# One pre-norm block on 8 cores: order of the second norm, and who lowers and masks the projections of two head groups

### What is the reference?

```python
x = x + 0.5 * ffn(layernorm(x))
x = x + attention(layernorm(x))
x = x + 0.5 * ffn(layernorm(x))

def ffn(x):
    t = x @ W_in + b_in
    probs = softmax(t @ W_gate + b_gate)
    topv, topi = top_k(probs, 2); topv = topv / sum(topv)
    mid = relu(einsum('nd,edh->neh', t, W1) + b1)
    moe = sum over e of route[:, e] * (mid[:, e] @ W2[e] + b2[e])   # route: topv at topi, else 0
    return moe @ W_out + b_out

def attention(x):
    scores = (q @ k.T) * rel_emb[clip(|i - j|, 0, 16)]     # causal: -inf above the diagonal
    return softmax(scores / sqrt(8)) @ v @ Wo + bo
```

### Which lines change?

The norm of the last four tiles stands directly behind the last addition on VectorE, ahead of the three projections behind the feed-forward. For group 3 (the fourth), the odd keys and both queries are made in banks 0 to 2: ScalarE rounds them, TensorE adds the low rows with a product by a diagonal matrix (low_rows, made by ScalarE in the feed-forward), and ScalarE copies the bank out; VectorE takes no part. The even-key masks of group 2 go from GpSimd to ScalarE, two during stage 1 and two during stage 2. Two even-key projections instead of one come behind the first maxima on VectorE.

```diff
@@ -160,6 +160,8 @@
         msk, m2 = sb("msk", [P, P]), sb("m2", [P, P])
         vaug = sb("vaug", [P, TILES, HEADS, 32])
         QF, QB = sb("QF", [P, GROUPS, CHUNK], BF16), sb("QB", [P, GROUPS, CHUNK], BF16)
+        ip_hi = mid_lo[:, 0, 0:3, :]
+        low_rows = sb("low_rows", [P, 2, P], BF16)
         PBUF = 3
         pr_hi = sb("pr_hi", [P, PBUF, CHUNK], BF16)
 
@@ -499,7 +501,10 @@
                         attn_pe_project(pe, 2 * (e - 5) + 1)
             down(CH - 1, EXPERTS - 1)
             if n == 1:
-                for i in BEHIND:
+                attn_pe_project(pe, BEHIND[0])
+                for k in range(len(IN_PLACE)):
+                    attn_pe_project_in_place(pe, k)
+                for i in BEHIND[1:]:
                     attn_pe_project(pe, i)
 
         def act_ffn_transposed(act, n, c):
@@ -582,7 +587,10 @@
                             attn_act_project(act, 2 * (e - 5))
                             attn_act_project(act, 2 * (e - 5) + 1)
             if n == 1:
-                for i in BEHIND:
+                attn_act_project(act, BEHIND[0])
+                for k in range(len(IN_PLACE)):
+                    attn_act_hi_in_place(act, k)
+                for i in BEHIND[1:]:
                     attn_act_project(act, i)
 
         def dve_ffn_hidden(dve, n, c):
@@ -767,9 +775,6 @@
                     if (n, c) == (1, 1) and e >= 5:
                         attn_dve_project(dve, 2 * (e - 5) + 1)
             add(CH - 1, EXPERTS - 1)
-            if n == 1:
-                for i in BEHIND:
-                    attn_dve_project(dve, i)
 
         def ffn_pool(pool, n):
 
@@ -825,6 +830,8 @@
 
             if step == 0:
                 act.wait_ge(s_p2, 16)
+                act.activation(low_rows[:, 0, :], ident, ACT.Identity, scale=c1[:, K1["qlo"]])
+                act.activation(low_rows[:, 1, :], ident, ACT.Identity, scale=c1[:, K1["klo"]])
                 act.activation(sq_far[:], rel[:, CLIP:CLIP + 1], ACT.Identity, scale=SCALE).then_inc(s_scale, 1)
                 act.activation(wq_sc[:, 1, :], wq, ACT.Identity, scale=SCALE)
                 act.wait_ge(s_scale, 1)
@@ -850,15 +857,16 @@
 
         FAR, NEAR, KEY_EVEN, KEY_ODD = range(4)
         PROJ = []
-        for g in range(GROUPS):
+        LOWERED = GROUPS - 1
+        for g in range(LOWERED):
             PROJ += [(KEY_ODD, g), (FAR, g), (NEAR, g)]
+        EVEN = len(PROJ)
         PROJ += [(KEY_EVEN, g) for g in range(GROUPS)]
-        EVEN = 3 * GROUPS
-        LATE = EVEN + 3
-        BEHIND, BESIDE = range(6, 9), range(9, EVEN)
+        LATE = EVEN + 2
+        BEHIND = range(6, EVEN)
         KEYS = [i for i, (what, _) in enumerate(PROJ) if what in (KEY_EVEN, KEY_ODD)]
 
-        PROJ_BANKS = (7, 6, 7, 6, 7, 6, 7, 4, 5, 7, 4, 5, 7, 4, 6, 5)
+        PROJ_BANKS = (7, 6, 7, 6, 7, 6, 7, 4, 5, 7, 4, 6, 5)
 
         def proj_bank(i):
             return PROJ_BANKS[i]
@@ -899,6 +907,31 @@
             pe.matmul(bank[b], wa_hi[:, w, g, :], t_lo[:, cols], start=False, stop=True).then_inc(a["pr_full"], 1)
             reader[b] = (a["pr_done"], i + 1)
 
+        IN_PLACE = ((KEY_ODD, 2), (FAR, 0), (NEAR, 1))
+
+        def attn_pe_project_in_place(pe, k):
+            w = IN_PLACE[k][1]
+            pe.matmul(bank[k], wa_hi[:, w, LOWERED, :], t_hi[:, 0:CHUNK], start=True, stop=False)
+            pe.matmul(bank[k], wa_lo[:, w, LOWERED, :], t_hi[:, 0:CHUNK], start=False, stop=False)
+            pe.matmul(bank[k], wa_hi[:, w, LOWERED, :], t_lo[:, 0:CHUNK], start=False,
+                      stop=True).then_inc(a["ip_full"], 1)
+
+        def attn_act_hi_in_place(act, k):
+            act.wait_ge(a["ip_full"], k + 1)
+            bias = c1[:, K1["kbias" if IN_PLACE[k][0] == KEY_ODD else "qbias"]]
+            act.activation(ip_hi[:, k, :], bank[k], ACT.Identity, bias=bias).then_inc(a["ip_hi"], 1)
+
+        def attn_pe_lower_in_place(pe, k):
+            pe.wait_ge(a["ip_hi"], k + 1)
+            rows = low_rows[:, int(IN_PLACE[k][0] == KEY_ODD), :]
+            pe.matmul(bank[k], rows, ip_hi[:, k, :], start=False, stop=True,
+                      skip_group_check=True).then_inc(a["ip_low"], 1)
+
+        def attn_act_in_place(act, k):
+            act.wait_ge(a["ip_low"], k + 1)
+            dst = (Kfull[0], QF, QB)[k][:, LOWERED, :]
+            act.activation(dst, bank[k], ACT.Identity).then_inc(a["ip_done"], 1)
+
         def attn_act_project(act, i):
             act.wait_ge(a["pr_full"], i + 1)
             if i >= PBUF:
@@ -944,19 +975,29 @@
             pool.wait_ge(a["pr_done"], i + 1)
             for j in range(first, last):
                 head = c1[:, K1["head"].start + j:K1["head"].start + j + 1]
-                ins = pool.tensor_tensor(key_place(i, j), keys_full(i).rearrange("p (s k) -> p s k", k=P),
+                ins = pool.tensor_tensor(key_place(*PROJ[i], j), keys_full(i).rearrange("p (s k) -> p s k", k=P),
                                          head.unsqueeze(2).to_broadcast([P, QS, P]), ALU.mult)
             if last == 4:
                 ins.then_inc(a["k_ready"], 1)
 
-        def attn_act_keys(act, i):
-
-            act.wait_ge(a["pr_done"], i + 1)
+        def attn_pool_keys_in_place(pool):
+            pool.wait_ge(a["ip_done"], 1)
             for j in range(4):
                 head = c1[:, K1["head"].start + j:K1["head"].start + j + 1]
-                ins = act.activation(key_place(i, j), keys_full(i).rearrange("p (s k) -> p s k", k=P), ACT.Identity,
+                ins = pool.tensor_tensor(key_place(KEY_ODD, LOWERED, j),
+                                         Kfull[0][:, LOWERED, :].rearrange("p (s k) -> p s k", k=P),
+                                         head.unsqueeze(2).to_broadcast([P, QS, P]), ALU.mult)
+            ins.then_inc(a["k_ready"], 1)
+
+        def attn_act_keys(act, i, ready, first=0, last=4):
+
+            act.wait_ge(a["pr_done"], i + 1)
+            for j in range(first, last):
+                head = c1[:, K1["head"].start + j:K1["head"].start + j + 1]
+                ins = act.activation(key_place(*PROJ[i], j), keys_full(i).rearrange("p (s k) -> p s k", k=P), ACT.Identity,
                                      scale=head)
-            ins.then_inc(a["k_second"], 1)
+            if last == 4:
+                ins.then_inc(ready, 1)
 
         def attn_dve_keys(dve, i):
 
@@ -1129,14 +1170,16 @@
             if kind == "B":
                 t, n, u = HALVES[i]
                 g, s = STAGES[t]
+                if i == 0:
+                    pe.wait_ge(a["ip_done"], len(IN_PLACE))
                 if i == 1:
                     wait_bank(pe, value_bank(0))
                 if t % 2 == 0 and 2 * t < len(STAGES) and n == 0 and u == 0:
                     pe.wait_ge(a["pr_done"], EVEN + g + 1)
 
-                    pe.wait_ge(a["k_ready"], g + 1 if g < 2 else GROUPS + g - 1)
-                    if g < 2:
-                        pe.wait_ge(a[("k_first", "k_second")[g]], 1)
+                    pe.wait_ge(a["k_ready"], g + 1 if g < LOWERED else GROUPS + 1)
+                    if g < LOWERED:
+                        pe.wait_ge(a[("k_first", "k_second", "k_third")[g]], 1)
                 if i >= 2:
                     pe.wait_ge(b_free[u], i // 2)
                 k0, k1_, band = far_steps(s)[n]
@@ -1244,6 +1287,9 @@
                 act_ffn_hidden_hi(act, 2, 0)
             elif kind == "RT" and i == ROUTE_ROUNDS // 2:
                 act_route_exp(act, 2, 0)
+
+            elif kind == "M" and i in (1, 2):
+                attn_act_keys(act, EVEN + 2, a["k_third"], 2 * i - 2, 2 * i)
 
         def pool_event(pool, kind, i):
             if kind == "M":
@@ -1356,9 +1402,9 @@
                 dve_ffn_gate(dve, 2, 0)
 
         def attention_pe(pe):
-            for i in BESIDE:
-                attn_pe_project(pe, i)
             attn_pe_values(pe, 0)
+            for k in range(len(IN_PLACE)):
+                attn_pe_lower_in_place(pe, k)
             attn_pe_input(pe, 1)
             for i in range(EVEN, len(PROJ)):
                 attn_pe_project(pe, i)
@@ -1367,21 +1413,24 @@
                 pe_event(pe, kind, i)
 
         def attention_act(act):
-            for i in BESIDE:
-                attn_act_project(act, i)
+            attn_act_in_place(act, 0)
+            attn_act_in_place(act, 1)
+            attn_act_input(act, 1)
+            attn_act_in_place(act, 2)
+            attn_act_project(act, EVEN)
+            attn_act_project(act, EVEN + 1)
             attn_act_values(act, 0)
-            attn_act_input(act, 1)
-            for i in range(EVEN, len(PROJ)):
-                attn_act_project(act, i)
+            attn_act_project(act, EVEN + 2)
+            attn_act_project(act, EVEN + 3)
             attn_act_values(act, 1)
-            attn_act_keys(act, EVEN + 1)
+            attn_act_keys(act, EVEN + 1, a["k_second"])
             for kind, i in EVENTS:
                 act_event(act, kind, i)
 
         def attention_dve(dve):
```

(12 more changed lines are left out.)

### What does the profiler show before the change?

How to read it: one execution, slowest core, us unless ns; L and a number is a source line. 1 busy time by engine, 2 the same in 40 slices (tenths; PEclk the granted TensorE clock), 3 DMA queues, 4 the chain that set the end, 5 groups by cost and what they waited for, 6 DMA issues and landing times.

```text
span 295.6 us, 7646 instructions; the slowest of 8 cores (288.0 to 295.6 us)
## 1 busy us (share of the span) xinstructions
PE 255.0 (86%) x2970; PEld 188.8 (64%) x2970; DVE 229.4 (78%) x672; ACT 193.4 (65%) x367; POOL 102.7 (35%) x113
## 2 busy tenths in 40 slices
PE   0599999999999999937899799799869998797993
PEld 0276877777767676514677566567647776675892
DVE  3436999988899999988777888988982078768673
ACT  2339999788998988527356354456526776386581
POOL 6332002000050063755999333334233034133341
PEclk9999999999999999968799999999968999999999
DMA  7992000000000000000000000000000000000000
GB/s 147 246 352 95 1 3 0 2 2 2 1 2 2 1 2 2 1 0 0 2 3 3 0 3 2 0 2 3 2 0 2 3 2 0 2 1 2 20 0 20
DMA packets 3219, 6.94 MB, mean 23 GB/s; under 512 B 240, under 2 KB 1904, under 8 KB 3184
## 3 DMA queue, kind: packets, MB, share of 16 engines
q1 hardware_dynamic: 3184, 6.45, 7.5%
HBM read 6.19 MB, written 0.26 MB: 22 GB/s over the span
## 4 chain that ended last, share of the span: by engine, by line
PE 48%; DVE 27%; ACT 8%; issue 6%; POOL 5%; DMA 4%; SPq 1%; ACTq 0%; DVEq 0%
PE PS L1200 5%; ACT shared L561 4%; PE PS L457 4%; DVE mid_lo L664 4%; PE PS L460 4%; PE PS L459 4%; DMA stage_km<-w 4%; PE PS L441 4%; PE PS L443 4%; PE PS L442 4%; PE PS L300 3%; PE PS L1182 3%; PE PS L1185 3%; POOL stage_km L947 2%; DVE mxp L1304 2%
## 5 line engine op out<-in xcount | busy, mean ns | idle before, releaser
L561 ACT ACTIVATE shared<-PS,par 128x512 f32<-128x512 f32 (+1 forms) x128 | 72.0, 591 | 13.0 <-PE PS L443 10.8
L457 PE MATMUL PS<-weights,mid_hi 128*128 128x128 bf16 x384 | 66.4, 219 | 6.5 <-DVE mid_lo L664 4.5
L1228 ACT ACTIVATE PT<-PS 128x512 f32<-128x512 f32 x80 | 45.1, 596 | 37.8 <-PE PS L1185 22.8
L460 PE MATMUL PS<-weights,mid_lo 128*128 128x128 bf16 x384 | 66.3, 219 | 0.0
L459 PE MATMUL PS<-weights,mid_hi 128*128 128x128 bf16 x384 | 66.3, 219 | 0.0
L664 DVE TENSOR_TENSOR mid_lo<-shared,mid_hi 128x512 bf16<-128x512 f32 x80 | 58.7, 742 | 4.9 <-ACT mid_hi L564 4.4
L564 ACT ACTIVATE mid_hi<-PS,par 128x512 bf16<-128x512 f32 x64 | 46.0, 719 | 0.0
L457 PEld LDWEIGHTS PS<-weights,mid_hi 128*128 128x128 bf16 x384 | 37.5, 98 | 10.7 <-issue 7.0
L441 PE MATMUL PS<-t_hi,weights 128*128 128x512 bf16 (+1 forms) x128 | 42.3, 331 | 0.4 <-ACT shared L561 0.4
L442 PE MATMUL PS<-t_lo,weights 128*128 128x512 bf16 (+1 forms) x128 | 42.2, 330 | 0.0
L443 PE MATMUL PS<-t_hi,weights 128*128 128x512 bf16 (+1 forms) x128 | 42.2, 330 | 0.0
(11 more groups left out here) (147 smaller groups left out, 486.3 us busy)
## 6 DMA issues: line engine op xcount, KB each, us to landing
stage_km<-w SPq DMA_DIRECT2D x8, 512.0 KB, 12.4
par<-p SPq DMA_DIRECT2D x1, 904.5 KB, 13.0
X<-x SPq DMA_DIRECT2D x2, 256.0 KB, 7.4
c<-k SPq DMA_DIRECT2D x1, 297.0 KB, 4.9
out<-X SPq DMA_DIRECT2D x2, 128.0 KB, 2.4
par<-p SPq DMA_DIRECT2D x1, 236.5 KB, 5.9
```

Source lines behind the costliest of these rows:

```text
L457: pe.matmul(o, m_h, w2_hi[:, e, ht, :], start=(ht == 0 and t == 0), stop=False, skip_group_check=True)
L460: ins = pe.matmul(o, m_l, w2_hi[:, e, ht, :], start=False, stop=(ht == HT - 1), skip_group_check=True)
L561: act.activation(units_of(n, c, q, ht, ht + 1)[:, 0, :], bank[ht][:, 0:width], ACT.Relu, bias=b1[:, HT * e + ht:HT * e + ht + 1]).then_inc ...
L1228: act.activation(PT[:, i % RING, :, :], bank[4 + i % 2].rearrange("p (j q) -> p j q", j=4), ACT.Exp).then_inc(a["exp_done"], 1)
```

### How fast was the old version?

| | before |
|---|---|
| median of 3 runs | 297.33 us |
| profiled execution: its time, the slowest core's span | 297.36 us, 295.6 us |
| busy: TensorE, VectorE, ScalarE, GpSimd | 255.0, 229.4, 193.4, 102.7 us |
| chain that ended last: TensorE, VectorE, ScalarE, GpSimd | 48%, 27%, 8%, 5% |
| TensorE waits for the norm of the last tiles | 3.5 us, from 125.9 to 129.4 us |
| TensorE granted clock, 121 to 129, 129 to 133, 133 to 142 us | 0.96, 0.50, 0.88 |
| VectorE's first reduction of scores begins | 137.63 us |
| busy of 8 us, 142 to 150 us: TensorE, VectorE, ScalarE, GpSimd | 7.67, 5.49, 3.91, 7.55 us |
| four key masks (one group's even keys) on ScalarE, on GpSimd | 2.54 us, 4.03 us |

### Did it help?

The edit cost 0.77% of the run time.

The changed kernel takes 299.88 us (median of 6 runs, 299.33 to 300.43) against 297.57 us for the kernel before on the same chip: ratio 1.0077, 95% interval 1.0056 to 1.0099. It is slower by 0.8%, where 3.5 us less was forecast. In some executions of these kernels, also of the one before, the cores of one die or both run slower by some per cent; ratios and means over cores leave these executions out, medians do not.

The account below looks back on a forecast made before the run. VectorE was taken to bound the kernel up to the first attention stage, GpSimd behind it. GpSimd's earlier turn to the maxima (-4.4), late projections (+0.4) and ScalarE copies (+0.5) gave -3.5 us: 293.8 us, range 292.3 to 296.0.

Parts of the forecast that it names:

- The step that failed: Ahead of the first maxima: VectorE's reductions ready at 140.40 - 2.3 - 0.8 = 137.3 us, GpSimd's two groups masked by 136.4.
- GpSimd would turn to them 4.4 us sooner: At the first maxima: without its third block of masks, GpSimd turns to them at about 137.4 us instead of 141.77.
- third block of masks: On GpSimd ahead of the first maxima: the third group's even-key masks, 4.03 us from 137.80, would be gone.
- TensorE's wait of 3.5 us for the norm: On TensorE ahead of the stages: the added products fall into the 3.5 us in which it waits for the norm.
- The norm's move: On VectorE behind the last addition: norm starts at about 122.0, 2.3 us sooner; low part at 129.6 instead of 131.89.
- the masks on ScalarE and the late projections: In the first stages: late projections cost about 0.4 us; gaps of 0.8 to 1.2 us take most of 2.54 us masks.
- the two small copies: In the feed-forward, where ScalarE is on the chain: two small ScalarE copies cost 0.5 us.
- let the gain pass to the end: In later stages: they are VectorE's and TensorE's and should keep the shift, -3.5 us in sum.

### Why was the prediction wrong?

**The main cause.** VectorE's four key masks, on which the first scores wait, took 4.26 us instead of 1.14, because the change put GpSimd's masks of the fourth group beside them. With one wait that holds GpSimd back until VectorE has masked, and nothing else, they took 1.14 us, the fifth attention stage began 3.1 us sooner, and the kernel went from 1.0077 of the time before (299.9 us) to 0.9951 (295.3 us, where the kernel before took 296.8 on the same chip). That is about 3.7 of the 5.8 us between forecast and result. The collision ate the gain; that the kernel came out slower and not level is the 2.6 us lost behind the seventh stage (below, on later stages). The Trainium skill, page "SBUF — State Buffer", section "SBUF: two separate sides", states that VectorE and GpSimd share a pair of ports that is an exclusive lock and not a split of bandwidth. The trace agrees: four masks of 0.35 us stretched to 1.12 us each beside four GpSimd masks of 1.04 to 1.09 us each, each VectorE mask ending just behind one of GpSimd's.

**The step that failed.** The prediction put the last reduction of the first maxima at 137.3 us, that is 15.3 us behind the last addition of the first feed-forward, and said that GpSimd would turn to them 4.4 us sooner than before. It worked with VectorE's durations as they stood, and moved GpSimd's masks to 128.3 to 136.4 us without asking what VectorE does in that time. The reduction came 17.4 us behind the last addition on core 5, the one read, and GpSimd turned to the maxima 2.1 us sooner, counted from the last addition on the mean of the cores. With the masks apart it was 4.6 us sooner (15.2 us against 19.8). The profile of the kernel before had the sign: two norm steps of 128x4, 0.17 us when alone, took 0.48 and 0.96 us beside GpSimd's masks.

**What held.** The norm starts directly behind the last addition, GpSimd has no third block of masks ahead of the maxima, and TensorE's wait of 3.5 us for the norm is gone. (It waits 3.6 us for the key masks instead.) The norm's move gave more than the 2.3 us named: on core 5 VectorE makes the low part of the transposed input, for which all even-key work waits, 3.4 us sooner. About 1 us of that comes from the norm itself, whose two small steps of 0.48 and 0.96 us beside GpSimd's masks now take 0.17 each. With the norm put back behind the three projections the kernel took 301.9 us (ratio 1.0171).

**Mis-sized: the masks on ScalarE and the late projections.** The prediction gave them 0.4 us and said that ScalarE's gaps would take most of the 2.54 us. The first four stages took 15.1 us instead of 13.1, and 13.1 with the third group's masks back on GpSimd, but then the first stage came 1.7 us later and the kernel took 299.2 us (ratio 1.0046). With the collision gone they still took 14.4 us. The term is 1.3 to 2.0 us on the mean. It is about 1 us on the cores with little half clock in these stages and about 2 on those with much; how it divides between masks and projections is open.

**Held in size as far as can be seen: the two small copies.** The two copies that ScalarE makes in the feed-forward for the fourth group were given 0.5 us. The last addition ended 0.2 us later on the mean of the cores, with the cores 5 us apart among themselves. The 0.5 us is neither shown nor excluded.

**Missed: later stages do not simply keep a shift.** The prediction let the gain pass to the end. From the seventh stage on the changed kernel lost 2.6 us on the mean, all in three places where TensorE ran at 1.2 GHz instead of 2.4 on more cores than before. Forty spare TensorE products in the idle time ahead of two of them removed the half clock there on all cores and 0.8% of the time; in the kernel before the same products removed 0.4%. By the mean over the cores they took off 3.4 us and 0.2 us. So by the slowest core, on which the time goes, about half of that tax is the change's, and by the mean nearly all of it. The Trainium skill, page "TensorE: Matmul & The Clock Gate", section "What's actually happening", says that the clock follows how busy the array has recently been. That the spare products keep it up agrees. Why the same idle time (0.85 and 0.72 us busy of 2 and 2 us) is followed by half clock in one kernel and not in the other is not settled. The third place, around 252 us, was not tested by itself; the changed kernel has it on 8 cores and on 3 with the spare products.

**The sum.** With the collision removed and the two half-clock places closed in both kernels, the change is worth 1.1%, about 3.4 us, against 3.5 forecast. The intervals allow 1.2 to 5.6 us; the mean over the cores says 2.9. The agreement is partly luck: a larger gain at the norm stands against larger costs of the masks on ScalarE.

### What carries over to other kernels?

When work is moved in time, list what the other engine does in the new place: a VectorE scale of bfloat16 in SBUF (0.35 us alone) took 1.12 us, and a 4-column step (0.16 us alone) up to 0.96 us, beside GpSimd's masks of 1.04 us. If VectorE's piece is short and waited for, and GpSimd's has slack, let GpSimd wait. When the start of a long pipeline shifts, compare the granted clock core by core behind it as well, and price a forecast shift as one that can be lost where TensorE idles.

### What was not expected of the hardware?

Small VectorE steps suffer most: 0.16 us became up to 0.96 us, a factor of six, against three for the masks. Two-input steps that read a PSUM bank and a bfloat16 tile (the projections, 0.74 us) ran beside GpSimd's masks at their usual length. GpSimd can lose too: in both kernels a GpSimd mask takes 2.62 us instead of 1.04 while VectorE subtracts one SBUF tile from another (mid_lo, 0.68 us each) at 112 to 118 us, and the last of these subtractions takes 1.52 us. And added work on TensorE paid: 40 products 0.11 us apart, some 4.4 us of TensorE's time, took 2.5 us off the changed kernel's time (0.8% of 297.6).
